# A 2048-round attention kernel: halved statistics, a rewoven opening, spread epilogue rows, a last projection in two parts

## The chip, the cores and the metric

The kernel runs on the eight cores of one Trainium2 chip. Each core works alone: core c has batch c // 4 and one quarter of the 8192 positions as its queries, and computes keys and values of all 8192 positions itself. The metric is the time on the device of the slowest core, in microseconds (us).

## What is computed

Cut to what matters (x is 2 x 8192 x 1024, 16 heads of 64, all latents 512 wide):

```
xn   = layernorm(x)
h    = layernorm(xn) * ln_scale + ln_bias
c_q  = h @ w_down_q.T;  c_kv = h @ w_down_kv.T
q, k = rope(c_q @ w_up_q.T), rope(c_kv @ w_up_k.T)     # per head
v    = c_kv @ w_up_v.T
s    = softmax(q k^T / 8) v  @ w_out.T + xn            # all 8192 keys
f    = xn @ base_w.T + base_b + 2 * sum_e gate_e (xn @ lora_A) lora_B[e]
out  = x + s * silu(f)
```

The softmax is taken without subtracting a maximum; its sums come out of a 65th column of the values.

## The kernel before

**Attention.** The score work is cut into 2048 rounds. A round is one ScalarE instruction (`EX`, line 872, the probs ACTIVATE): the exponential of the scores of 128 keys against 512 queries for two heads, 128 x 1024. TensorE runs the two score matmuls of round i + 2 (`QK`, line 818) behind it, and in every second round sixteen 65-column matmuls (`AV`, line 842) that multiply two rounds of probabilities with the values. Eight rounds are a visit: one block of 1024 keys, one pair of heads, one chunk c of 512 queries. At the end of a visit VectorE adds the 128 x 520 result into the accumulator `accU` (step `SP`, lines 1002 and 1005). There are 8 key blocks (256 rounds each); the first and the last go through the heads within a query chunk, the others through the chunks within a head pair.

**Units.** Everything else of TensorE is a list of units made by `_units`: `T` (transpose a layer-normed tile), `C` and `CQ` (key and query latents), `K` and `Q` (with rope, in two halves per group of four heads), `V` (a value tile for eight heads), `RL`, `GT`, `FB` (router, gates, base projection), `AT` and `O` (transpose and output projection of the epilogue). Each unit writes one of two PSUM banks, 6 and 7, in turn, and VectorE evicts it. A unit has a due round; `_plan` weaves the units' matmuls between the rounds, spread evenly towards the due rounds. Units with due None run before round 0, in the order of the list.

**Order.** `_plan` writes one list of steps. Every engine goes through that list and does its own steps, so the list is each engine's order. Steps that hang on a unit are put in when it ends (`finish`) or some rounds later (`later`). Those that matter here: `X` loads an x tile; `ST` makes the statistics of two x tiles on VectorE (four `bn_stats`, two aggregations, lines 960 to 970); `LN` and `H` on ScalarE or GpSimd make the layer norm; `RS` stores a roped pair of halves to `k_h` or `q_h`, `VS` two value tiles to `v_h`, `KL`, `VL` and `QL` load one head pair's keys, values and queries of a visit back, all of them on SyncE's one queue; a key load waits for the stores of its keys. The staging buffers of roped halves (`rope`) and value tiles (`vst`) are few, so an eviction into one waits until an earlier store from it has landed. `XS` stores a normalised chunk to `xh_h` and `W` loads base weights, from GpSimd's queue. `RT` computes the ratios that the epilogue needs, in one step that goes from VectorE to ScalarE, back and again.

**The beginning.** Before round 0 stand eight `T`, the latents of two chunks, `K`, `Q` and `V` of the first heads, listed in `_units` with due None. Key and value loads are put in as pairs, once both are ready (`data_ready`), and all loads of the opening after the last unit.

**The epilogue.** A query chunk c is complete after its visit with block 7 and the last pair. Then `NO` normalises a tile of 128 rows (lines 1017 and 1019, into what was `xhT`), `AT` transposes it, two `O` units of eight matmuls project it, VectorE multiplies with the gate and adds the prepared residual (lines 1181 and 1184), `OS` stores. `XG` loads half a row tile of x and of the gate, `XA` prepares the residual: one GpSimd instruction (line 1395) and two of VectorE (lines 1054 and 1056). Chunks 0 to 2 have their epilogue woven into later rounds. Chunk 3 has all of it behind round 2047: the tail.

## Time and profile before

| | us |
|---|---|
| median of 3 runs | 2192.91 (2191.35 to 2196.38) |
| profiled execution | 2200.55 |
| its span on the slowest core (core 6) | 2198.9 |
| spans of the eight cores | 2181.5 to 2198.9 |
| ScalarE busy | 1954.5 (89%), of this the 2048 exponentials 1913.0 |
| TensorE busy | 1945.1 (88%) |
| VectorE busy | 912.1 (41%) |
| GpSimd busy | 316.9 (14%) |

Busy shares are averages over stages with different limits, so what bounds the kernel is read stretch by stretch. Times in the rows count from the start of the span. PE is TensorE's matmuls, PEld its weight loads, DVE VectorE, ACT ScalarE, POOL GpSimd, SPq SyncE's queue; PEclk is the clock granted to TensorE as a share of full speed. Idle time of an engine is shown in brackets in front of the instruction that ended it, with what released it.

### The profile page before, as it was taken

How to read it: one execution, taken by the hardware profiler on the slowest of the kernel's cores; microseconds unless marked ns; L12 is line 12 of the kernel's file. 1: busy time of each engine (PE TensorE's matmuls, PEld its weight loads, DVE VectorE, ACT ScalarE, POOL GpSimd, SP SyncE). 2: the span in 40 equal slices, each digit the busy share in tenths (PEclk: the TensorE clock that was granted, in tenths of full speed). 3: DMA queues.
4: the chain of work that ended last, by engine and by line, in shares of the span. 5: the costliest groups of instructions: out<-in, count | busy, mean ns of one | idle time of the engine just before them, and what ended most of it. 6: DMA issues, size and time to landing. Idle time of an engine off the chain costs nothing.

```text
span 2198.9 us, 60462 instructions; the slowest of 8 cores (2181.5 to 2198.9 us)
## 1 busy us (share of the span) xinstructions
PE 1945.1 (88%) x23299; PEld 975.6 (44%) x23664; DVE 912.1 (41%) x1627; ACT 1954.5 (89%) x2201; POOL 316.9 (14%) x144
## 2 busy tenths in 40 slices
PE   3668998999999999999999999999998888986996
PEld 2224444444444444444444444444444444443443
DVE  4556444433444343334434333433432222234566
ACT  3147897999999999999999999999999999996993
POOL 0013122014003101400320130010000000014232
PEclk9889999999999999999999999999999999998998
DMA  7544447332223223222322322233221221245663
GB/s 212 129 132 148 135 148 172 110 94 88 70 77 102 81 71 88 84 79 79 105 69 68 92 86 70 72 76 110 72 70 57 81 81 59 86 125 175 191 200 112
DMA packets 159268, 228.56 MB, mean 104 GB/s; under 512 B 14096, under 2 KB 104208, under 8 KB 157584
## 3 DMA queue, kind: packets, MB, share of 16 engines
q1 hardware_dynamic: 153552, 204.96, 32.2%
q0 software_dynamic: 5440, 19.70, 3.6%
q8 instruction: 200, 3.28, 0.6%
q14 instruction: 76, 0.62, 0.1%
HBM read 171.95 MB, written 59.24 MB: 105 GB/s over the span
## 4 chain that ended last, share of the span: by engine, by line
PE 60%; ACT 17%; DVE 9%; issue 8%; DMA 4%; SPq 1%; POOL 1%; DVEq 0%; another core or an unknown queue 0%; POOLq 0%; ACTq 0%
PE ps L818 22%; PE ps L842 19%; PE ps L801 18%; ACT probs L872 15%; DVE bst L960 2%; DMA ckv<-g_h 1%; DMA k_r<-k_h 1%; DVE accU L1005 1%; DVE rope L1112 1%; DVE rope L1114 1%; PE ps L754 1%; ACT wdkv L926 1%; DVE rope L1122 1%; POOL wkv L1395 1%; SPq L1197 1%
## 5 line engine op out<-in xcount | busy, mean ns | idle before, releaser
L872 ACT ACTIVATE probs<-ps 128x1024 bf16<-128x1024 f32 x2048 | 1913.0, 1125 | 164.9 <-PE ps L818 160.8
L818 PE MATMUL ps<-q_r,k_r 64*128 64x512 bf16 x4096 | 807.1, 388 | 59.7 <-ACT probs L872 33.8
L842 PE MATMUL ps<-v_r,probs 128*128 128x65 bf16 x16384 | 681.8, 194 | 61.2 <-DVE accU L1005 52.1
L842 PEld LDWEIGHTS ps<-v_r,probs 128*128 128x128 bf16 x16384 | 560.3, 98 | 298.1 <-issue 298.1
L818 PEld LDWEIGHTS ps<-q_r,k_r 64*128 64x128 bf16 x4096 | 215.2, 93 | 528.9 <-issue 474.0
L1351 POOL TENSOR_SCALAR h_r<-x_r,st,rr 128x1024 bf16<-128x1024 f32 x56 | 214.8, 3836 | 1168.8 <-PE ps L754 1073.9
L1005 DVE TENSOR_TENSOR accU<-ps,accU 128x520 f32<-128x520 f32 x224 | 156.4, 698 | 328.1 <-PE ps L842 327.4
L1131 DVE CAST vst<-ps 128x512 bf16<-128x512 f32 x128 | 88.1, 691 | 249.3 <-PE ps L801 193.0
L801 PE MATMUL ps<-wkv,ckv 128*128 128x512 bf16 x439 | 136.9, 387 | 22.0 <-issue 12.0
L801 PE MATMUL ps<-ckv,wkv 128*128 128x512 bf16 x432 | 136.5, 390 | 16.5 <-issue 10.9
L801 PE MATMUL ps<-xhT,wdkv 128*128 128x512 bf16 x411 | 129.8, 396 | 13.1 <-issue 8.3
L1108 DVE TENSOR_TENSOR rope<-ps,trig 128x512 bf16<-128x512 f32 x80 | 55.3, 691 | 132.1 <-PE ps L801 107.8
L1112 DVE TENSOR_TENSOR rope<-ps,trig 128x512 bf16<-128x512 f32 x80 | 55.1, 689 | 104.2 <-PE ps L801 91.4
L1097 DVE TENSOR_SCALAR ckv<-ps,vecs 128x512 bf16<-128x512 f32 x64 | 47.9, 749 | 121.4 <-PE ps L801 83.1
L1395 POOL TENSOR_SCALAR wkv<-wdu,st,own 128x512 f32<-128x512 f32 x32 | 73.6, 2303 | 133.5 <-DMA ckv<-g_h 129.0
L1382 POOL DMA_DIRECT2D g_h<-wdkv x32 | 17.3, 540 | 473.3 <-DVE wdkv L1061 473.3
L960 DVE BATCH_NORM_STATS2 bst<-x_r 128x6 f32<-128x512 f32 x128 | 78.9, 678 | 0.0
L801 PE MATMUL ps<-wdu,xhT 128*128 128x512 bf16 x208 | 67.4, 383 | 11.5 <-issue 5.9
L801 PE MATMUL ps<-x_r,xhT 128*128 128x512 bf16 x223 | 65.9, 401 | 11.8 <-DVE xhT L1174 6.3
L754 PE MATMUL ps<-ident,h_r 128*128 128x128 bf16 x512 | 48.8, 226 | 28.1 <-ACT h_r L901 21.8
L1081 DVE COPY xhT<-ps 128x1024 bf16<-128x1024 bf16 x64 | 44.0, 688 | 53.0 <-PE ps L754 52.7
L801 PEld LDWEIGHTS ps<-wkv,ckv 128*128 128x128 bf16 x512 | 32.8, 98 | 72.5 <-issue 66.5
(82 smaller groups left out, 794.8 us busy)
## 6 DMA issues: line engine op xcount, KB each, us to landing
x_r<-xb SPq DMA_DIRECT2D x64, 512.0 KB, 4.3
q_r<-q_h SPq DMA_DIRECT2D x256, 128.0 KB, 3.7
v_r<-v_h SPq DMA_DIRECT2D x112, 264.0 KB, 4.6
k_r<-k_h SPq DMA_DIRECT2D x112, 256.0 KB, 4.5
v_h<-vst SPq DMA_DIRECT2D x64, 264.0 KB, 3.1
k_h<-rope SPq DMA_DIRECT2D x128, 128.0 KB
g_h<-wdkv POOLq DMA_DIRECT2D x32, 256.0 KB, 2.3
wdu<-xb SPq DMA_DIRECT2D x32, 256.0 KB, 4.0
```

Source lines behind the costliest of these rows:

```text
L754: return e.transpose(bank_bf(b)[:, 128 * n:128 * (n + 1)], h_ring(unit[1])[:, 128 * n:128 * (n + 1)], ident[:, :])
L801: return e.matmul(bank(b), lhs, rhs, start=first, stop=last)
L818: mm = e.matmul(bank(2 * (i % 2) + h), k_r[64 * h:64 * (h + 1), ko:ko + 128], q_r[64 * h:64 * (h + 1), qo:qo + 512], start=True, stop=True)
L842: mm = e.matmul(bank(4 + h)[:, 65 * q:65 * (q + 1)], probs[:, po + 128 * q:po + 128 * (q + 1)], v_r[:, vo:vo + 65], start=(k == 0 and q == ...
L872: ins = e.activation(probs[:, p:p + 1024], ps[:, s:s + 1024], AF.Exp, scale=0.125)
L960: ins = e.bn_stats(bst[:, 12 * j + 6 * q:12 * j + 6 * q + 6], x_ring(t)[:, 512 * q:512 * (q + 1)])
L1005: e.tensor_tensor(dst, src, dst, ALU.add).then_inc(sem["spl"], 1)
L1108: e.tensor_tensor(rope[:, 0:512], bank(b), cos, ALU.mult)
L1112: e.tensor_tensor(rope[:, 1024:1536], bank(b), sin, ALU.mult)
L1131: e.tensor_copy(bass.AP(vst, 16 * VP * (n % 2) + 2 * VP * (t % 2), [[32 * VP, 128], [4 * VP, 4], [VP, 2], [1, 64]]), bank(b).rearrange("p ...
L1351: e.tensor_scalar(h_ring(t), x_ring(t), st[:, 2 * t:2 * t + 1], rr[:, t:t + 1], ALU.subtract, ALU.mult).then_inc(sem["hD"], 1)
L1395: e.tensor_scalar(ep_buf(2, n), ep_buf(0, n), st[:, 2 * t:2 * t + 1], own[:, 32 + t:33 + t], ALU.subtract, ALU.mult).then_inc(sem["xnD"], 1)
```

## The change

1. **Statistics in two steps.** `ST` for tile pair p becomes (p, 0) and (p, 1), two `bn_stats` each, the second with the aggregations. In the loop they are put into rounds whose place k within the visit is not 5, 6 or 7, two rounds apart; before, the whole step came at the moment when a unit ended.
2. **Another order of the beginning.** Value tiles 1 to 7 go behind the rope of key chunk 1, and the second pairs of heads of both chunks, with two value tiles of the second half, come before round 0. Halves of `K` and `Q` are woven with `V`, `T`, `C`. Keys and values are loaded on their own conditions, and `loads(0)` is asked after every unit matmul of the opening. Some weight conversions, statistics and table loads move; the first two `XS` wait for scores 4 and 12. Later blocks' units are due six rounds later (18 instead of 24 ahead of the block), the FFN's 14 rounds sooner (1842 instead of 1856).
3. **Epilogue rows spread.** Chunk 0's `XG` start 2 rounds behind its end instead of 10, its `XA` follow five rounds apart instead of one. The two first `NO` of a chunk go one and two rounds behind the visit's end. `RT` becomes four steps four rounds apart (`RT`, `RA`, `RU`, `RB`).
4. **Last projection in two parts.** For chunk 3, the eight heads of pairs 0 to 3 are projected after visit (7, 3, 3), within the loop (`"lo"`: four transposes and four matmuls a unit, the sum of the product and the residual kept in `a`). Behind the loop only the other eight heads are left: `NH` (normalise), `AH` (eight transposes of two row tiles), `CH` (copy on ScalarE), `OH` (four matmuls each into eight banks), `EH` (multiply, add).

The multiplications with the values stay in every second gap.

```diff
 def _units():
+    FFN_DUE = 1842
-    rope("K", 0, 0, None)
-    rope("Q", 0, 0, None)
-    for t in range(4):
-        add(("V", t, 0), None)
...
+                 [("K", 0, 0, 0), ("T", 6), ("K", 0, 0, 1), ("T", 7),
+                  ("C", 1, 0), ("Q", 0, 0, 0), ("C", 1, 1), ("Q", 0, 0, 1),
+                  ("C", 1, 2), ("C", 1, 3),
+                  ("K", 1, 0, 0), ("V", 0, 0), ("K", 1, 0, 1)] +
+                 [("V", t, 0) for t in range(1, 8)] +
+                 [("K", 0, 1, 0), ("V", 0, 1), ("K", 0, 1, 1), ("K", 1, 1, 0),
+                  ("V", 1, 1), ("K", 1, 1, 1)]):
+        add(unit, None)
...
-        t0 = 256 * b - 24
+        t0 = 256 * b - 18
...
 def _plan():
+    def slot(n):
+        while n % 8 in (5, 6, 7):
+            n += 1
+        return n
...
+        if now is not None and step[0] == "ST":
+            later.setdefault(slot(now + 1 + 2 * step[2]), []).append(step)
...
-                add(("RT",))
+                for n, what in enumerate(("RT", "RA", "RU", "RB")):
+                    later.setdefault(slot(now + 4 * n + 2), []).append((what,))
...
     while todo[pos][1] is None:
         matmul(None)
+        loads(0)
...
-    loads(0)
...
-                        for unit in epilogue_units(c):
...
-                                later.setdefault(i + 10 + n, []).append(("XG", n))
-                                later.setdefault(i + 17 + n, []).append(("XA", n))
+                if VIS[v][:2] == (NB - 1, NG - 1 if c < NCH - 1 else 3):
+                    due = (i + 72, i + 72, i + 58, NP - 2)[c]
+                    for unit in epilogue_units(c):
...
+                            later.setdefault(i + 2 + n, []).append(("XG", n))
+                            later.setdefault(slot(i + 9 + 5 * n), []).append(
+                                ("XA", n))
...
-    c = NCH - 1
-    for unit in epilogue_units(c):
...
+    for j in range(2):
+        add(("NH", j))
+    for j in range(2):
+        add(("AH", j))
+        add(("CH", j))
+    for n in range(24, 32):
+        add(("OH", n))
+        add(("EH", n))
+        add(("OS", n))
...
 def build_nc():
+                if cc < 2:
+                    e.wait_ge(sem["QK"], 8 * cc + 4)
                 e.dma_start(out=xh_h[128 * cc:128 * (cc + 1), :],
```

**SyncE, at the end of the opening**, from the first rope store of key chunk 0 on. Before:

```order
L1265 DMA v_h<-vst 128x4x264 x2
L1257 DMA k_h<-rope 4x32x512 x2
L1265 DMA v_h<-vst 128x4x264 x2
L1304 DMA q_r<-q_h 128x512 x2
L1280 DMA k_r<-k_h 128x1024
L1293 DMA v_r<-v_h 128x1056
L1280 DMA k_r<-k_h 128x1024
L1293 DMA v_r<-v_h 128x1056
L1257 DMA k_h<-rope 4x32x512 x4
L1257 DMA q_h<-rope 4x32x512 x2
```

Now:

```order
L1434 DMA q_r<-q_h 128x512 x2
L1387 DMA k_h<-rope 4x32x512 x2
L1410 DMA k_r<-k_h 128x1024 x2
L1395 DMA v_h<-vst 128x4x264 x4
L1423 DMA v_r<-v_h 128x1056 x3
L1387 DMA k_h<-rope 4x32x512 x2
L1395 DMA v_h<-vst 128x4x264
L1387 DMA k_h<-rope 4x32x512 x2
L1410 DMA k_r<-k_h 128x1024
L1387 DMA q_h<-rope 4x32x512 x2
L1434 DMA q_r<-q_h 128x512
```

The value stores (`v_h<-vst`) stood ahead of the key loads (`k_r<-k_h`); now two key loads stand ahead of all of them, and the opening holds two more pairs of key stores.

**VectorE, around one statistics step of the middle** (`L1005`, in the new code `L1096`, is the add into `accU` that ends a visit). Before:

```order
L1097 TENSOR_SCALAR ckv<-ps,vecs 128x512
L1081 COPY xhT<-ps 128x8x128
L960 BN_STATS bst<-x_r 128x6 x4
L965 BN_AGGR st<-bst 128x2 x2
L970 TENSOR_SCALAR t<-st 128x2
L1005 TENSOR_TENSOR accU<-ps,accU 128x520
```

Now:

```order
L1219 TENSOR_SCALAR ckv<-ps,vecs 128x512
L1096 TENSOR_TENSOR accU<-ps,accU 128x520
L1203 COPY xhT<-ps 128x8x128
L1053 BN_STATS bst<-x_r 128x6 x4
L1059 BN_AGGR st<-bst 128x2 x2
L1064 TENSOR_SCALAR t<-st 128x2
L1219 TENSOR_SCALAR ckv<-ps,vecs 128x512
L1096 TENSOR_TENSOR accU<-ps,accU 128x520
```

The `bn_stats` stood directly ahead of an add and now follow one.

**VectorE, at the end of the program.** Before:

```order
L1181 SCALAR_TENSOR_TENSOR ckv<-ps,ckv 128x512
L1184 TENSOR_TENSOR ckv<-ckv,wkv 128x512
L1005 TENSOR_TENSOR accU<-ps,accU 128x520
L1017 RECIPROCAL recs<-accU 128x16
L1019 TENSOR_TENSOR xhT<-accU,recs 128x1024
L1017 RECIPROCAL recs<-accU 128x16
L1019 TENSOR_TENSOR xhT<-accU,recs 128x1024
L1054 SCALAR_TENSOR_TENSOR wkv<-wkv,ckv 128x512
L1056 TENSOR_TENSOR wkv<-wkv,wdu 128x512
```

Now (`L1176` and `L1178` are `XA`, `L1307` and `L1314` the two steps of a first-half output unit, `L1142` and `L1144` `EH`):

```order
L1176 SCALAR_TENSOR_TENSOR wkv<-wkv,ckv 128x512
L1178 TENSOR_TENSOR wkv<-wkv,wdu 128x512
L1307 SCALAR_TENSOR_TENSOR wdu<-ps,ckv 128x512
L1314 TENSOR_TENSOR wkv<-wkv,wdu 128x512
L1096 TENSOR_TENSOR accU<-ps,accU 128x520
L1123 RECIPROCAL recs<-accU 128x16
L1128 TENSOR_TENSOR xhT<-accU,recs 128x512 x2
L1123 RECIPROCAL recs<-accU 128x16
L1128 TENSOR_TENSOR xhT<-accU,recs 128x512 x2
L1142 SCALAR_TENSOR_TENSOR ckv<-ps,ckv 128x512
L1144 TENSOR_TENSOR ckv<-ckv,wkv 128x512
```

The last add into `accU` was followed by the whole epilogue of a chunk, with `XA` steps among it; now the `XA` and the first halves stand ahead of the add, and `NH` and `EH` alone behind it.

## Rows read from the trace of the kernel before

**Rows 1.** Stretches: length, then busy us (instructions) of PE, PEld, DVE, ACT, POOL; PEclk, DMA, GB/s.
```profile
0.00:97.10 97.10, 47.96 (x280) 22.20 (x284) 45.51 (x98) 23.87 (x29) 4.14 (x11) 0.92 0.73 183
97.10:206.00 108.90, 84.85 (x785) 38.20 (x798) 60.25 (x110) 63.17 (x70) 15.30 (x4) 0.90 0.45 127
206.00:420.40 214.40, 191.78 (x2239) 95.54 (x2272) 100.80 (x177) 186.35 (x203) 43.74 (x18) 0.97 0.55 148
420.40:1638.80 1218.40, 1142.45 (x14170) 576.31 (x14393) 477.50 (x835) 1185.86 (x1333) 162.87 (x48) 0.99 0.29 82
...
1955.60:2097.70 142.10, 114.78 (x1445) 59.32 (x1466) 75.20 (x108) 120.39 (x130) 44.66 (x21) 0.94 0.60 176
...
2162.80:2198.90 36.10, 20.09 (x110) 9.60 (x112) 25.74 (x37) 0.02 (x1) 6.72 (x3) 0.81 0.27 98
```

**Rows 2.** SyncE's queue, opening: start, us, line, op, tensors, [idle before <-releaser].
```profile
84.40 1.11 SPq L1257 DMA_DIRECT2D k_h<-rope  x2
...
90.85 0.32 SPq L1280 DMA_DIRECT2D k_r<-k_h  x1
```

**Rows 3.** TensorE's timeline before the first scores.
```profile
66.83 1.02 PE L801 MATMUL ps<-wkv,ckv 128*128 128x512 bf16 x4 [1.23 <-DVE rope L1109]
...
71.47 7.07 PE L801 MATMUL ps<-xhT,wdkv 128*128 128x512 bf16 x31
...
96.47 1.04 PE L818 MATMUL ps<-q_r,k_r 64*128 64x512 bf16 x4 [9.50 <-DMA k_r<-k_h]
```

**Rows 4.** The eight value stores of the opening (line 1265).
```profile
DMA to landing us min/median/max: 2.9/7.6/11.9
```

**Rows 5.** VectorE's groups: line, op, shapes, xcount | busy, mean ns | idle, releasers.
```profile
L1108 DVE TENSOR_TENSOR rope<-ps,trig 128x512 bf16<-128x512 f32 x80 | 55.3, 691 | 132.1 <-PE ps L801 107.8 <-remote 23.1 <-issue 0.4
...
L1019 DVE TENSOR_TENSOR xhT<-accU,recs 128x1024 bf16<-128x1024 f32 x16 | 20.1, 1254 | 1.7
```

**Rows 6.** TensorE's timeline, two rounds with three projection matmuls between.
```profile
226.55 0.66 PE L842 MATMUL ps<-v_r,probs 128*128 128x65 bf16 x16
...
228.54 0.66 PE L842 MATMUL ps<-v_r,probs 128*128 128x65 bf16 x16
```

**Rows 7.** ScalarE's timeline, three long waits for scores.
```profile
129.18 1.02 ACT L872 ACTIVATE probs<-ps 128x1024 bf16<-128x1024 f32 x1 [8.49 <-PE ps L818]
...
138.39 1.02 ACT L872 ACTIVATE probs<-ps 128x1024 bf16<-128x1024 f32 x1 [6.84 <-PE ps L818]
...
378.45 1.02 ACT L872 ACTIVATE probs<-ps 128x1024 bf16<-128x1024 f32 x1 [7.69 <-PE ps L818]
```

**Rows 8.** A visit's end with statistics ahead of it: VectorE, then ScalarE.
```profile
721.79 2.46 DVE L960 BATCH_NORM_STATS2 bst<-x_r 128x6 f32<-128x512 f32 x4
...
726.83 1.94 ACT L872 ACTIVATE probs<-ps 128x1024 bf16<-128x1024 f32 x2 [2.21 <-PE ps L818]
```

**Rows 9.** Chain of waits, 340 to 385 us: the step at 357.68.
```profile
357.68 19.77 DMA k_r<-k_h
```

**Rows 10.** ScalarE's timeline at the ratio step.
```profile
1472.68 0.22 ACT L906 ACTIVATE own<-own 128x16 f32<-128x16 f32 x1 [1.67 <-DVE own L1027]
```

**Rows 11.** The start of the epilogue: ScalarE, then GpSimd.
```profile
2001.00 1.02 ACT L872 ACTIVATE probs<-ps 128x1024 bf16<-128x1024 f32 x1 [16.91 <-PE ps L818]
...
1981.48 15.11 POOL L1395 TENSOR_SCALAR wkv<-wdu,st,own 128x512 f32<-128x512 f32 x6 [1.31 <-DMA ckv<-g_h]
```

**Rows 12.** The tail: VectorE's last add, then TensorE.
```profile
2164.15 0.69 DVE L1005 TENSOR_TENSOR accU<-ps,accU 128x520 f32<-128x520 f32 x1
...
2175.69 6.51 PE L801 MATMUL ps<-x_r,xhT 128*128 128x512 bf16 x16 [6.34 <-DVE xhT L1174]
```

**Rows 13.** VectorE beside GpSimd, the group, and GpSimd's step.
```profile
2059.52 0.91 DVE L1056 TENSOR_TENSOR wkv<-wkv,wdu 128x512 f32<-128x512 f32 x1
...
L1056 DVE TENSOR_TENSOR wkv<-wkv,wdu 128x512 f32<-128x512 f32 x32 | 24.3, 760 | 3.7 <-DVE wkv L1054 0.5
...
2143.95 2.07 POOL L1395 TENSOR_SCALAR wkv<-wdu,st,own 128x512 f32<-128x512 f32 x1 [3.03 <-DMA ckv<-g_h]
```

More of the change, by code:

```diff
@@ L126, with count, weave @@
 COST = {"T": 0.25, "RL": 0.25, "GT": 1.0, "AT": 0.25}
+def count(unit):
+    return 4 if unit[-1] == "lo" else COUNT[unit[0]]
+def weave(a, b):
+    out, n = [], 0
+    for i, u in enumerate(a):
+        out.append(u)
+        while n < len(b) and (n + 1) * len(a) <= (i + 1) * len(b) + 0.5:
+            out.append(b[n])
+            n += 1
+    return out + b[n:]
 def _units():
     todo = []
+    FFN_DUE = 1842
     def add(unit, due):
@@ L181, in _units @@
     for gq in range(4):
-        rope("Q", 2, gq, 128 + 16 * gq - 12)
-        add(("T", 12 + gq), 128 + 16 * gq - 12)
-        add(("C", 2, gq), 128 + 16 * gq - 12)
+        for unit in weave(halves("Q", 2, gq),
+                          [("T", 12 + gq), ("C", 2, gq)]):
+            add(unit, 128 + 16 * gq - 12)
     for m in range(4):
@@ L187, in _units @@
     for gq in range(4):
-        rope("Q", 3, gq, 192 + 16 * gq - 12)
-        add(("T", 16 + gq), 192 + 16 * gq - 12)
-        add(("C", 3, gq), 192 + 16 * gq - 12)
+        for unit in weave(halves("Q", 3, gq),
+                          [("T", 16 + gq), ("C", 3, gq)]):
+            add(unit, 192 + 16 * gq - 12)
     for b in range(1, NB):
-        t0 = 256 * b - 24
+        t0 = 256 * b - 18
         step = 64 if b < NB - 1 else 16
@@ L271, in pull @@
                     add(step)
+                    stored.add(step)
     def soon(now, step):
@@ L275, in soon @@
             add(step)
+            stored.add(step)
         else:
@@ L356, in _plan, with k_ready, v_ready, loads @@
     pos, sub, spent = 0, 0, 0.0
+    stored = set()
+    def k_ready(l):
+        b, g = LOADS[l]
+        return ("RS", 2 * b + 1, g // 2, "K") in stored
+    def v_ready(l):
+        b, g = LOADS[l]
+        return ("VS", 4 * b + 3, g // 4) in stored
+    qloaded, kloaded, vloaded = 0, 0, 0
+    def loads(i):
+        nonlocal qloaded, kloaded, vloaded
+        while qloaded < NV and (qloaded < QR or 8 * (qloaded - QR + 1) <= i):
+            _, g, c = VIS[qloaded]
+            if ("RS", c, g // 2, "Q") not in stored:
+                break
+            add(("QL", qloaded))
+            qloaded += 1
+        def has_slot(l):
+            return (l < len(LOADS) and
+                    (l < 3 or 8 * (LOAD_LAST[l - 3] + 1) + 1 <= i))
+        while (has_slot(kloaded) and k_ready(kloaded) or
+               has_slot(vloaded) and v_ready(vloaded)):
+            if has_slot(kloaded) and k_ready(kloaded):
+                add(("KL", kloaded))
+                kloaded += 1
+            if has_slot(vloaded) and v_ready(vloaded):
+                add(("VL", vloaded))
+                vloaded += 1
     def matmul(now):
@@ L751, in unit_matmul @@
             b = bank_of[unit]
-            first, last = n == 0, n == COUNT[kind] - 1
+            first, last = n == 0, n == count(unit) - 1
             if kind == "T":
@@ L1224, in sync_program @@
             if kind == "WS":
-                for name in ("dq", "uk", "uq", "uv"):
+                for name in (("dq", "uk"), ("uq", "uv"))[step[1]]:
                     staged(name)
```

306 lines of the change are left out of this document (177 added, 129 removed).

## The prediction

> **What bounds the kernel now.** I read the table of stretches first [rows 1]: it cuts the span at the first exponential, after rounds 64, 256, 1536, 1856 and 1984, and at the last exponential. (A round is one probs ACTIVATE, a visit is eight rounds.) In the long middle ScalarE is busy 1185.86 of 1218.40 us: there only 32.5 us can be won. Outside it ScalarE stands still for 97 us before the first exponential, 46 us in rounds 0 to 63, 28 us in rounds 64 to 255, 22 us at the start of the epilogue and 36 us after the last exponential. So the end is set by ScalarE in the middle, and at both ends by whatever keeps it waiting. I then looked, stretch by stretch, at what ends those waits.
>
> The profiled execution took 2200.55 us (span 2198.9, 1.65 around it), 7.64 over the median of the runs, 2192.91. The sum is made against 2200.55 and then lowered by 7.64. A measurement of this kernel can tell about 0.2% (4.4 us) from no change.
>
> **Before the first exponential: +7 us.** Now the last rope of key chunk 1 is stored from 84.40, its load is issued at 90.85, and TensorE, idle for 9.50 us, starts at 96.47 [rows 2, 3]. The change moves four value tiles behind that rope (4.6 us of TensorE, from 66.83 to 71.47 [rows 3]) and one statistics step away from the query projection; I take 6 us, so the rope ends at 78. But SyncE's order, shown above, now has both key loads ahead of all four value stores. A key load waits for the store of its keys, 6.4 us now [rows 2], so the queue stands until 85, and the first value store leaves at 86. The value buffers are two, so the fifth tile's eviction waits for that store: landings took 2.9 to 11.9 us, 7.6 at the median [rows 4]. With 5 us each for the first and third store the value tile that follows is evicted at 98; behind it come a second half of a rope, another pair of halves and a value tile (some 5.5 us at 0.69 an operation [rows 5]), all ahead of the first score matmul on TensorE. That gives 104 for the first exponential. With 2.9 us a store it is 98, with 7.6 it is 108; if SyncE isn't held at all, 95. So +7, ends -2 and +11.
>
> **Rounds 0 to 63: -21 us.** Two rounds with three projection matmuls take 1.99 us of TensorE [rows 6]; four such matmuls took 1.02 us [rows 3], so 0.25 each, and 1.24 for the two rounds without them. Counted in TensorE's order these rounds hold 160 such matmuls before and 145 after (and 18 and 32 small transposes at 0.08): 32 x 1.24 + 160 x 0.25 + 1.4 = 81 us against 79 us. Measured are 108.90 [rows 1]. The 28 us over it are waits: those of 8.49 and 6.84 us [rows 7], where value evictions waited for a store behind two loads of x, go, because two of the second-half value pairs are now stored before round 0 and no ring of stores stands behind x any more. Three undivided statistics (2.46 us and what follows them, [rows 8]) cost up to 3 us each and mostly go. I leave 9 us of waits: 88 us. Ends: 79 (only the work) and 101 (a gain of 8, the one wait removed).
>
> **Rounds 64 to 255: -11 us.** 258 matmuls instead of 272 (3.5 us), 14 fewer transposes (1 us), statistics off the end of a visit (4 us). The wait of 7.69 us at 378.45 [rows 7] ends with a key load that landed after 19.77 us [rows 9], beside four base-weight loads from GpSimd's queue. These loads stay together, since GpSimd runs ahead of the rounds; the layer-norm step in front of them ends some 2.5 rounds sooner against the visits, so I take 2.5 us off that wait. Ends -4 and -15.
>
> **Rounds 256 to 1535: -21 us.** Where a statistics step stands directly ahead of the add into accU that ends a visit, the add waits: at 721.79 four BN_STATS of 2.46 us and their aggregation run in front of it, and ScalarE stops 2.21 us [rows 8]; what TensorE has queued by then costs the next rounds another microsecond or so. DVE's order has that neighbourhood 14 times before and once after. Four of the 14 fall right before the add, at about 3.5 us each: 14 us. The others, further ahead, I put at some 0.3 each: 3 us. The ratio step (RT) stops ScalarE 1.67 us, then again [rows 10]; in four steps it costs its three 0.2 us instructions: -2. Key halves that hit the end of a visit become 13 instead of 19, at about half a microsecond: -2. In all 21 of the 32.5 idle us. If steps only change places, -12; if nearly all idle time goes, -28.
>
> **Rounds 1536 to 1855: +1 us.** The due time 1842 instead of 1856 packs 41.7 matmuls into 32 rounds where 40.5 were: 0.3 us each, partly returned in the empty rounds before 1856. Ends -2 and +4.
>
> **Rounds 1856 to 1983: -16 us.** ScalarE stands 16.91 us until 2001.00, because DVE does eight XA steps in a row, each behind GpSimd's operation (six in 15.11 us), and the add into accU is queued behind them [rows 11]. Now the eight stand five rounds apart and mostly right after an add; GpSimd needs 2.52 us of each 4.6. The 16 loads for them are still issued together, and a key load behind them can now show, up to 2 us. Ends -10 and -18. The cover of that load was the stall itself.
>
> **Rounds 1984 to the end: -1 us.** The tail behind the last add into accU runs from 2164.15 to 2198.9 [rows 12]: 34.1 us after its 0.69. What remains there after the change: a reciprocal and two half-width products (1.6 us, half of the 1.25 us of L1019 each [rows 5]), eight transposes (1.0), ScalarE's copy of 1024 columns (1.0 as the probs one), four matmuls at the low clock (TensorE had 1.2 GHz there, 16 took 6.51 us [rows 12]; 1.6 us), eight pairs of DVE operations at 1.4 us and a little waiting (12 us), the last store (2.9, the shortest of [rows 4]), hops (0.4): 20.5. So -13.6. Against it, rounds 2015 to 2030 get 35 matmuls and 8 transposes, 8 x 1.24 + 8.75 + 0.6 = 19 us against 15 now; and in the last 17 rounds DVE gets 8 output pairs and 6 XA pairs at 1.4 us, two normalisations at 1.0, four half copies at 0.4 and three adds at 0.7: 25 us where the rounds last 15.6. The last add stands behind all of these, +12 us. What is taken off the tail is paid ahead of it. Ends -8 (waits overlap) and +8 (GpSimd late with the last XA).
>
> On the shared port: a DVE add with both inputs in SBUF took 0.91 us beside GpSimd, where the mean of all 32 is 0.76; GpSimd's step took 2.07 alone [rows 13] and 2.52 beside DVE (15.11 for six, [rows 11]). So six steps in the last 17 rounds cost DVE 1 to 3 us, which the range holds. The Trainium skill's page "SBUF — State Buffer" (section "Who interferes with whom") has a DVE instruction with two SBUF inputs and a GpSimd instruction that reads SBUF exclude each other for a whole instruction. By that rule the six steps could hold DVE 6 x 2.07 = 12 us instead; the trace's 0.91 speaks against it.
>
> **The sum.** +7 - 21 - 11 - 21 + 1 - 16 - 1 = -62: 2138.5, and 7.64 less is **2131 us**.
>
> **The rivals.** (a) The forecast, 0.52. (b) The value stores land fast and the end overlaps: first exponential at 95, the end at -8: 9 + 7 less, 2115 us. For it: the shortest landing of 2.9 us; against: the queue order. 0.17. (c) The order of the beginning brings nothing. Both xh_h stores (1 MB each) now wait for scores and leave in rounds 4 and 12, beside x, keys, values and queries; a burst like the one at 357.68 delayed a key load to 19.77 us [rows 9]. Then rounds 0 to 63 stay at 109 us: 2131 + 21 + 7 = 2159 us, the 7 for a second such wait. 0.14. The page "DMA: Bandwidth & Descriptors" of the Trainium skill (section "Issuing engines are not separate DMA queues") says that transfers from all queues run on the same engines and mix; by that rule GpSimd's stores delay SyncE's loads, and the 19.77 us agree. (d) The port holds DVE for whole instructions: +10, 2141 us, 0.05. (e) The statistics don't leave the end of a visit, since a step not yet done is pulled forward by the next tile: -21 becomes -5, 2147 us. Against it: the order shows one such place. 0.06. (f) Slower: SyncE is held at a key load until the store ahead of it lands, and all stores, queries and x behind it wait; one such wait cost 8.49 us [rows 7]. The change wins 62, so from 8 of these waits on (8 x 8.49 = 68) it is slower; with 9 of them 2207 us. Block 0 has 32 key loads, but only 8 wait for new keys. 0.03. (g) Several small returns together, within 0.2%: 0.03.
>
> **How the numbers follow.** The likeliest is 2131. The ends of the seven terms don't fall together; their half-widths (8, 11, 5.5, 8, 3, 4, 8) give 19 us as independent, and some 30 as mostly common, since all rest on one profile. The range 2101 to 2162 takes in (b) to (e) and leaves out (f), (g) and a remainder. Faster 0.94, same 0.03, slower 0.03.
>
> **What would show it.** The first exponential near 104 with SyncE's value stores behind the key loads; rounds 0 to 63 in 80 to 101 us; no DVE statistics longer than 1.3 us ahead of an add; no ScalarE wait of 10 us or more in the epilogue, with XA steps apart; the last 32 rounds 8 to 12 us longer, and some 20 us behind the last add. It is wrong if the first exponential comes before 95, if a new wait over 8 us repeats by visit, or if the middle keeps its 32 us idle.

## The result, and the profile after

The changed kernel takes 2159.69 us (median; 2156.78 to 2160.21), the kernel before 2192.13; the ratio is 0.9846 with a 95% interval of [0.9829, 0.9863]. The forecast was 2131 us, in a range of 2101 to 2162: faster, as said, by 1.5%, and inside the range, but the gain is 32 us where 62 were forecast. That is near the slow end of the range; the terms below show which steps missed. The profiled execution took 2156.78 us (span 2155.2). In run 11 below, four cores had a lower granted clock (0.967 to 0.971) than the others; there only the other four are read.

The changed kernel's stretches, cut at the same rounds as [rows 1]; the columns are the same. The first row ends at the first exponential, the last but one at the last.

```profile
0.00:103.60 103.60, 55.21 (x308) 24.32 (x308) 52.42 (x109) 23.58 (x29) 3.07 (x9) 0.94 0.59 163
103.60:195.20 91.60, 80.27 (x800) 37.59 (x798) 61.86 (x116) 63.30 (x72) 21.46 (x8) 0.94 0.55 171
195.20:406.10 210.90, 194.52 (x2243) 93.79 (x2243) 90.84 (x158) 185.85 (x202) 36.88 (x16) 0.95 0.52 146
406.10:1603.00 1196.90, 1171.64 (x14410) 575.90 (x14409) 483.09 (x845) 1183.42 (x1332) 162.77 (x48) 1.00 0.29 84
1603.00:1924.60 321.60, 292.48 (x3590) 144.44 (x3588) 87.38 (x200) 315.75 (x379) 17.32 (x32) 0.99 0.24 77
1924.60:2048.10 123.50, 116.47 (x1463) 59.19 (x1464) 73.56 (x106) 119.42 (x130) 44.34 (x20) 0.99 0.68 202
2048.10:2130.40 82.30, 72.52 (x792) 35.04 (x790) 56.89 (x89) 62.15 (x65) 27.51 (x13) 0.96 0.51 159
2130.40:2155.20 24.80, 10.91 (x64) 5.55 (x64) 17.83 (x29) 2.05 (x2) 0.00 (x0) 0.81 0.22 85
```

Against the cuts of before, slowest core against slowest core:

| stretch | before | after | difference | forecast (ends) |
|---|---|---|---|---|
| to the first exponential | 97.1 | 103.6 | +6.5 | +7 (-2 to +11) |
| rounds 0 to 63 | 108.9 | 91.6 | -17.3 | -21 (-30 to -8) |
| rounds 64 to 255 | 214.4 | 210.9 | -3.5 | -11 (-15 to -4) |
| rounds 256 to 1535 | 1218.4 | 1196.9 | -21.5 | -21 (-28 to -12) |
| rounds 1536 to 1855 | 316.8 | 321.6 | +4.8 | +1 (-2 to +4) |
| rounds 1856 to 1983 | 142.1 | 123.5 | -18.6 | -16 (-18 to -10) |
| rounds 1984 to the end | 101.2 | 107.1 | +5.9 | -1 (-8 to +8) |
| sum | 2198.9 | 2155.2 | -43.7 | -62 |

Two readings carry most of the table. The first is the middle: ScalarE's exponentials there, before and then after (line, form, count, busy, mean ns, then the idle time ahead of them and what ended it).

```profile
L872 ACT ACTIVATE probs<-ps 128x1024 bf16<-128x1024 f32 x1282 | 1183.0, 1149 | 28.6 <-PE ps L818 28.1
```

```profile
L958 ACT ACTIVATE probs<-ps 128x1024 bf16<-128x1024 f32 x1281 | 1180.1, 1157 | 8.1 <-PE ps L880 8.1
L965 ACT ACTIVATE lnt<-t 128x2 f32<-128x2 f32 x20 | 6.8, 338 | 3.4 <-DVE t L1064 3.4
```

The idle time behind TensorE's scores went from 28.6 to 8.1 us. A new one of 3.4 us came: the layer norm's first step on ScalarE (`L965`) now waits for VectorE's `t`, the last product of the second half of the statistics.

The second is the start of the span. SyncE's queue, then VectorE and TensorE, in the changed kernel (which answers [rows 2, 3]):

```profile
78.61 1.10 SPq L1387 DMA_DIRECT2D k_h<-rope  x2
83.53 0.81 SPq L1410 DMA_DIRECT2D k_r<-k_h  x2
84.44 9.84 SPq L1395 DMA_DIRECT2D v_h<-vst  x4
...
88.64 1.29 DVE L1253 CAST vst<-ps 128x512 bf16<-128x512 f32 x2 [7.53 <-DMA v_h<-vst]
...
89.48 3.57 PE L863 MATMUL ps<-wkv,ckv 128*128 128x512 bf16 x8 [7.20 <-DVE vst L1253]
```

The keys' store leaves at 78.61, the loads of these keys at 83.53, and only then the first value store. Its landing at 88.6 ends a wait of VectorE of 7.53 us ahead of the fifth value tile, and TensorE stands for 7.20 us behind it. The eight matmuls that follow take 3.57 us; at 61.97 us, before the gap, eight of the same shape took 1.89.

### The profile page after: what moved, and what is told of

Its sections match the earlier page's. It is cut to its first block, busy times and chain, and to the rows that moved or that the text cites. A ratio compares the mean times of both kernels' runs of the same rounds, so it can differ in the third digit from the quotient of the medians.

```text
span 2155.2 us, 60920 instructions; the slowest of 8 cores (2146.6 to 2155.2 us)
## 1 busy us (share of the span) xinstructions
PE 1994.0 (93%) x23664; PEld 975.8 (45%) x23664; DVE 923.9 (43%) x1649; ACT 1955.5 (91%) x2203; POOL 313.3 (15%) x144
## 4 chain that ended last, share of the span: by engine, by line
PE 66%; ACT 19%; DVE 6%; issue 5%; DMA 2%; SPq 1%; DVEq 0%; POOL 0%; ACTq 0%; POOLq 0%
PE ps L880 23%; PE ps L863 21%; PE ps L904 21%; ACT probs L958 17%; DMA k_r<-k_h 1%; DVE bst L1053 1%; PE ps L816 1%; DVE rope L1234 1%; DVE accU L1096 1%; DVE rope L1236 1%; ACT wdkv L1018 1%; DMA ckv<-g_h 1%; DVE rope L1244 0%; DMA ident<-ident_bf 0%; ACT gate L1010 0%
## 5 line engine op out<-in xcount | busy, mean ns | idle before, releaser
L904 PE MATMUL ps<-v_r,probs 128*128 128x65 bf16 x16384 | 682.2, 194 | 21.0 <-DVE accU L1096 17.2
L1096 DVE TENSOR_TENSOR accU<-ps,accU 128x520 f32<-128x520 f32 x224 | 156.5, 699 | 372.5 <-PE ps L904 372.4
L863 PE MATMUL ps<-wkv,ckv 128*128 128x512 bf16 x512 | 153.9, 389 | 10.1 <-DVE vst L1253 7.7
L863 PE MATMUL ps<-xhT,wdkv 128*128 128x512 bf16 x512 | 154.2, 389 | 5.6 <-DVE xhT L1203 2.7
L863 PE MATMUL ps<-ckv,wkv 128*128 128x512 bf16 x512 | 154.6, 388 | 4.9 <-DVE rope L1231 3.8
L863 PE MATMUL ps<-wdu,xhT 128*128 128x512 bf16 x256 | 80.0, 385 | 7.1 <-DVE h_r L1279 7.1
L1514 POOL DMA_DIRECT2D g_h<-wdkv x32 | 17.3, 541 | 467.0 <-DVE wdkv L1183 467.0
L863 PEld LDWEIGHTS ps<-xhT,wdkv 128*128 128x128 bf16 x512 | 35.7, 98 | 62.0 <-issue 53.7
```

Source lines behind the costliest of these rows:

```text
L863: return e.matmul(bank(b), lhs, rhs, start=first, stop=last)
L904: mm = e.matmul(bank(4 + h)[:, 65 * q:65 * (q + 1)], probs[:, po + 128 * q:po + 128 * (q + 1)], v_r[:, vo:vo + 65], start=(k == 0 and q == ...
L1096: e.tensor_tensor(dst, src, dst, ALU.add).then_inc(sem["spl"], 1)
```

## Experiments

Each run is the changed kernel with one part edited, except the last, which edits the kernel before, and two that combine edits. Ratios are to the kernel before on the same chip; stretches are of each run's slowest core, and "median core" is the median of its eight.

**1. Value stores ahead of the first key loads.**

```diff
+        def k_first(l):
+            return k_ready(l) and (l > 1 or v_ready(l))
...
-            if has_slot(kloaded) and k_ready(kloaded):
+            if has_slot(kloaded) and k_first(kloaded):
                 add(("KL", kloaded))
```

> The changed kernel, with the first two key loads held back in SyncE's order until the four value stores of the first block have been issued. Theory of the prediction (SyncE's queue stands at the key load, and with it the value stores and the eviction of the fifth value tile): VectorE's wait of 7.53 us ahead of that tile falls below 2 us, TensorE's gap of 7.20 us goes with it, the first exponential comes at 96 to 98 us instead of 103.6, and the whole is 5 to 8 us shorter than the changed kernel. Rival (the stores' own landing of some 4 us, or the amount of work ahead of the first scores, sets the start): first exponential at 101 us or later, the whole within 2 us.

Measured: ratio 0.9819 [0.9785, 0.9852], not to be told from the changed kernel's 0.9846; 2155.5 and 2156.9 us. VectorE's rows, and the stretch of rounds 0 to 63:

```profile
86.17 1.29 DVE L1256 CAST vst<-ps 128x512 bf16<-128x512 f32 x2 [3.60 <-DMA v_h<-vst]
...
130.43 1.29 DVE L1056 BATCH_NORM_STATS2 bst<-x_r 128x6 f32<-128x512 f32 x2 [2.04 <-DMA x_r<-xb]
...
138.61 0.50 DVE L1245 TENSOR_TENSOR rope<-rope 128x512 bf16<-128x512 bf16 x1 [2.14 <-DMA k_h<-rope]
...
99.40:195.80 96.40, 80.53 (x800) 37.91 (x798) 62.27 (x116) 63.50 (x73) 21.11 (x8) 0.95 0.58 164
```

The wait ahead of the fifth value tile falls from 7.53 to 3.60 us, and the first exponential comes at 99.4, 4.2 us sooner. So SyncE did stand at the key load, and that was about half of the wait; the other half is a value store's own landing, as the rival had it, so neither side's figure for the first exponential (96 to 98, or 101 and later) came out. But round 64 begins at 195.8, where it began at 195.2: statistics now wait 2.04 us for an x tile, and a rope 2.14 us for its store behind four x loads. The later start had covered these. The mechanism is shown. Of the 4.1 us that the median core wins at the start, 1.0 is left at round 64 (193.4 against 194.4) and 1.0 at the end of the span (2151.3 against 2152.3), which the whole times can't tell from nothing.

**2. Base-weight loads paced by rounds.**

```diff
                 if name == "base":
                     e.wait_ge(sem["unitM"], unit_done(("Q", 3, 3, 1)))
+                    e.wait_ge(sem["QK"], rounds)
```

Here `rounds` counts the exponentials ahead of the step in the plan. In the changed kernel, GpSimd's queue, the step of the chain of waits and ScalarE's wait were:

```profile
339.81 0.60 POOL L1466 DMA_DIRECT2D wdu<-base_w_p  x1
...
340.93 1.60 POOL L1466 DMA_DIRECT2D wdu<-base_w_p  x3
...
343.48 20.86 DMA k_r<-k_h
...
365.33 1.02 ACT L958 ACTIVATE probs<-ps 128x1024 bf16<-128x1024 f32 x1 [10.99 <-PE ps L880]
```

> The changed kernel, with each of the four base-weight loads on GpSimd's queue held until the scores of the round at which the plan places it, sixteen rounds apart. Theory: the key load that takes 20.86 us is slow because the four 1 MB loads are issued together right ahead of it; the wait of 10.99 us at round 215 falls to 3 us or less and the whole is 8 to 11 us shorter than the changed kernel. Rival (SyncE's own loads and stores around it are enough to delay the key load): the wait stays at 8 us or more, the whole within 2 us.

Measured: ratio 0.9778 [0.9755, 0.9802], 2144.8 to 2150.0 us, some 12 less than the changed kernel. (The expectation calls them 1 MB loads; the trace has four of 512 KB each.) With pacing:

```profile
340.77 0.60 POOL L1466 DMA_DIRECT2D wdu<-base_w_p  x1
...
354.80 0.53 POOL L1466 DMA_DIRECT2D wdu<-base_w_p  x1 [12.89 <-PE ps L880]
...
357.74 4.10 ACT L958 ACTIVATE probs<-ps 128x1024 bf16<-128x1024 f32 x4 [2.43 <-PE ps L880]
```

```profile
197.50:396.90 199.40, 185.06 (x2208) 92.79 (x2243) 90.81 (x158) 185.42 (x202) 36.81 (x16) 0.99 0.55 153
```

The four loads are now 14 to 19 us apart, the wait falls from 10.99 to 2.43 us, and the stretch from 210.9 to 199.4. The loads' own median landing falls from 18.5 to 7.3 us. The burst was the cause of that wait. The Trainium skill's page "DMA: Bandwidth & Descriptors" (section "Issuing engines are not separate DMA queues"), which the forecast used for a rival, agrees with this: GpSimd's loads delayed a load of SyncE's queue.

**3. Statistics undivided.**

```diff
-        if now is not None and step[0] == "ST":
-            later.setdefault(slot(now + 1 + 2 * step[2]), []).append(step)
-        elif now is None and step in hold:
+        if now is None and step in hold:
```

> The changed kernel, with both halves of a statistics step put in at once where the unit ends, as in the kernel before. Theory of the prediction (the statistics ahead of the add that ends a visit are worth 17 of the 21 us gained in rounds 256 to 1535): the stretch of rounds 256 to 1535 grows from 1197 to 1208 to 1216 us, the whole by 11 to 20 us. Rival (the gain of that stretch came from the other due times and the rope halves): it stays below 1202 us, the whole grows by 5 us or less.

Measured: ratio 0.9886 [0.9863, 0.991], 2167.8 to 2173.5 us. Rounds 256 to 1535 take 1213.6 us (median core 1212.2 against 1197.3). VectorE at one visit's end, ScalarE behind it, and ScalarE's group of that stretch:

```profile
659.38 1.27 DVE L1051 BATCH_NORM_STATS2 bst<-x_r 128x6 f32<-128x512 f32 x2
660.82 1.29 DVE L1051 BATCH_NORM_STATS2 bst<-x_r 128x6 f32<-128x512 f32 x2 [0.17 <-DVE bst L1051]
...
662.84 0.70 DVE L1094 TENSOR_TENSOR accU<-ps,accU 128x520 f32<-128x520 f32 x1
...
665.31 1.02 ACT L956 ACTIVATE probs<-ps 128x1024 bf16<-128x1024 f32 x1 [3.22 <-PE ps L878]
...
L956 ACT ACTIVATE probs<-ps 128x1024 bf16<-128x1024 f32 x1282 | 1182.2, 1151 | 27.3 <-PE ps L878 27.1
```

This is [rows 8] again: statistics of 3.5 us directly ahead of the add, and ScalarE stands 3.22 us. Its idle time in the stretch is back at 27.3 us. So 15 to 17 of the 21.5 us won in the middle are the statistics'.

The run showed something else too: rounds 0 to 63 became shorter, 87.3 us (median core 87.5 against 92.8). In the changed kernel ScalarE waits there for the statistics themselves:

```profile
161.36 0.20 ACT L965 ACTIVATE lnt<-t 128x2 f32<-128x2 f32 x1 [3.50 <-DVE t L1064]
...
175.81 0.20 ACT L965 ACTIVATE lnt<-t 128x2 f32<-128x2 f32 x1 [3.37 <-DVE t L1064]
```

The second of these waits is gone with undivided statistics, since `t` is then ready before ScalarE comes to the layer norm; the first stays at 3.50 us. Halving pays where the add waits and costs where the layer norm waits.

**4. The last projection undivided.**

```diff
-                if VIS[v][:2] == (NB - 1, NG - 1 if c < NCH - 1 else 3):
+                if VIS[v][:2] == (NB - 1, NG - 1):
...
-    for j in range(2):
-        add(("NH", j))
...
+    for unit in epilogue_units(NCH - 1):
+        todo.append((unit, None))
+        add(("U", unit, 0, count(unit)))
+        finish(unit, NP)
```

> The changed kernel, with the last chunk's projection undivided behind the last round, as in the kernel before; the rest as changed. Theory of the prediction (what the two parts take off the tail is paid ahead of it): the last 64 rounds go from 81 back to 64 to 68 us, the part behind the last exponential from 25 to 35 to 37 us, the whole between 7 us shorter and 2 us longer. Rival (the two parts are worth some 10 us): the whole grows by 8 to 12 us, because the last 64 rounds stay at 74 us or more for another reason.

The run also puts the due round of chunk 2's epilogue back from 58 to 64 rounds behind its end, since nothing has to follow it in the loop.

Measured: ratio 0.9787 [0.9751, 0.9822], 2147.8 to 2150.6 us, some 10 less than the changed kernel. Rounds 1984 to the end:

```profile
2046.60:2109.70 63.10, 58.84 (x733) 29.94 (x742) 40.33 (x59) 60.74 (x65) 20.32 (x10) 1.00 0.63 188
2109.70:2146.50 36.80, 20.33 (x110) 9.85 (x112) 25.37 (x37) 0.00 (x0) 7.12 (x3) 0.76 0.28 101
```

Up to the last exponential 63.1 us instead of 82.3, behind it 36.8 instead of 24.8 (median cores: 19.5 less, 10.6 more). So the two parts, with the earlier due round that they need, cost 7 to 10 us on the whole. In the changed kernel, stretches (columns as in [rows 1]), VectorE and TensorE near the end read:

```profile
2081.33:2102.14 20.81, 17.77 (x178) 8.35 (x177) 11.85 (x19) 13.70 (x16) 4.65 (x2) 0.92 0.45 133
2104.85:2135.20 30.35, 21.43 (x223) 10.35 (x221) 25.48 (x41) 15.41 (x16) 11.18 (x5) 0.94 0.24 83
...
2086.21 0.68 DVE L1307 SCALAR_TENSOR_TENSOR ckv<-ps,ckv 128x512 f32<-128x512 f32 x1
...
2087.03 0.59 PE L863 MATMUL ps<-x_r,xhT 128*128 128x512 bf16 x2 [3.04 <-DVE ckv L1307]
...
2089.53 1.81 PE L863 MATMUL ps<-x_r,xhT 128*128 128x512 bf16 x4
...
2130.52 0.64 PE L904 MATMUL ps<-v_r,probs 128*128 128x65 bf16 x16 [0.62 <-ACT probs L958]
...
2134.51 0.69 DVE L1096 TENSOR_TENSOR accU<-ps,accU 128x520 f32<-128x520 f32 x1
```

ScalarE is idle 20 of the 82 us. The loss has three places:

- Rounds 2016 to 2029 take 20.8 us where they took 13.3. Here chunk 2's whole output units still run. Their two banks make TensorE wait for an eviction (3.04 us), which VectorE reaches at 2086.21, behind an add, an `XA` step and the first `NO` of the half; the next four matmuls take 1.81 us.
- From round 2030 to the last exponential it is 28.3 us (26.9 to 28.4 over the cores) where it was 17.2. Here the first halves run, with four matmuls a unit. In the second row above, from their first transposes to the last add, VectorE is busy 25.5 of 30.4 us and TensorE 21.4: neither all the time, since TensorE waits for evictions (0.6 to 1.1 us each) and VectorE for matmuls (0.7 to 0.9).
- The last values are multiplied by 2131.2, but VectorE comes to the last add only at 2134.51. It ends 4.8 us behind the last exponential, where it was 2.0.

**5. The old beginning.** The edit puts the list of the kernel before back into `_units`, with its `with_unit`, its paired loads and its table and weight steps:

```diff
-    while todo[pos][1] is None:
-        matmul(None)
-        loads(0)
+    while todo[pos][1] is None:
+        matmul(None)
+    loads(0)
...
-    for unit in ([("C", 0, j) for j in range(4)] +
...
+    rope("K", 0, 0, None)
+    rope("Q", 0, 0, None)
+    for t in range(4):
+        add(("V", t, 0), None)
```

> The changed kernel with the beginning of the kernel before (order of the units up to the queries of chunk 3, key and value loads in pairs behind the last unit of the opening, the xh_h stores without their wait for scores); statistics, epilogue and last projection as changed. Theory of the prediction (the new beginning costs 7 us ahead of the first exponential and wins some 20 in rounds 0 to 63): first exponential at 94 to 97 us instead of 103.6, rounds 0 to 63 in 104 to 109 us instead of 92, round 64 begins 4 to 10 us later than in the changed kernel. Rival (the gain of rounds 0 to 63 is that of the halved statistics): rounds 0 to 63 in 97 us or less and round 64 no later than in the changed kernel.

Measured: 2168.04 us, one run.

```profile
0.00:97.50 97.50, 47.42 (x280) 22.06 (x284) 45.93 (x98) 23.86 (x29) 4.23 (x11) 0.94 0.68 183
97.50:206.20 108.70, 86.21 (x784) 38.58 (x797) 60.61 (x110) 63.02 (x70) 15.33 (x4) 0.90 0.46 132
```

First exponential 6.1 us sooner, rounds 0 to 63 17.1 us longer, round 64 at 206.2 instead of 195.2 (median core 204.5 against 194.4). The theory holds, at the edge of its ranges: the new beginning is worth 10 to 11 us.

**6. XA steps in a burst.**

```diff
-                            later.setdefault(i + 2 + n, []).append(("XG", n))
-                            later.setdefault(slot(i + 9 + 5 * n), []).append(
+                            later.setdefault(i + 10 + n, []).append(("XG", n))
+                            later.setdefault(i + 17 + n, []).append(
                                 ("XA", n))
```

> The changed kernel with the eight XA steps of chunk 0 one round apart from 17 rounds behind its end and the XG loads from 10 rounds behind it, as in the kernel before. Theory of the prediction (eight XA steps in a row hold VectorE and with it the add that ends a visit): a ScalarE wait of 13 to 18 us comes back near round 1883 and rounds 1856 to 1983 take 135 to 142 us instead of 123. Rival (the spread of NO and the later due times removed the wait): no wait above 6 us there, the stretch below 128 us.

Measured: 2171.29 us. Rounds 1856 to 1983 take 136.6 us, and the wait of [rows 11] is back:

```profile
1966.77 1.02 ACT L958 ACTIVATE probs<-ps 128x1024 bf16<-128x1024 f32 x1 [12.62 <-PE ps L880]
```

The theory holds, though the wait is a little under the 13 us expected: 12.62 us lies in the 11.4 to 16.9 us that it took on the cores of the kernel before.

**7. The FFN due at 1856.**

```diff
-    FFN_DUE = 1842
+    FFN_DUE = 1856
```

> The changed kernel with the due round of the FFN's units back at 1856 instead of 1842. Theory (1.2 more matmuls in 32 rounds make the 4.7 us by which rounds 1536 to 1855 grew): that stretch falls from 321.5 to 316 to 318 us, and rounds 1856 to 1983 stay within 2 us. Rival (the growth comes from the spacing of the gate steps): 320 us or more remain.

Measured: 2164.2 us, one run. Median cores: rounds 1536 to 1855 318.9 instead of 321.5, rounds 1856 to 1983 133.5 instead of 122.4. Neither theory: only 2.6 of the 4.6 us by which the median core grew come back, and the epilogue loses 11. VectorE and ScalarE there:

```profile
1940.34 0.69 DVE L1176 SCALAR_TENSOR_TENSOR wkv<-wkv,ckv 128x512 f32<-128x512 f32 x1 [8.17 <-POOL wkv L1527]
...
1955.54 1.02 ACT L958 ACTIVATE probs<-ps 128x1024 bf16<-128x1024 f32 x1 [6.57 <-PE ps L880]
```

The first XG loads wait for the last FFN unit and the stores of its gates, XA for them, and the add for XA. The earlier due time had paid for the spread of the XA steps. Rounds 256 to 1535 came out 5 us shorter in this run (median core 1192.1), and 4 in the fifth (1193.5), where only the places of the units against the visits differ. Of this, 2.1 and 2.5 us are the layer norm's wait for `t`, which falls from 3.4 us to 1.3 and 0.9; why the rest goes is not settled.

**8. The last projection undivided, over eight banks.** The steps `NH`, `AH`, `CH`, `OH`, `EH` take whole rows; the copies `CH` are ScalarE's, where run 4 has them on VectorE:

```diff
-                    due = (i + 72, i + 72, i + 58, NP - 2)[c]
+                    due = (i + 70, i + 64, i + 52)[c]
...
     for n in range(24, 32):
         add(("OH", n))
+        if n in (24, 25):
+            add(("AH", n - 22))
+            add(("CH", n - 22))
         add(("EH", n))
...
-                for k in range(4):
+                for k in range(8):
                     mm = e.matmul(
                         bank(HI_BANK[n - 24]),
```

> The changed kernel with the last chunk's projection undivided behind the last round, but there pipelined over eight banks (four normalisations, eight transposes and a ScalarE copy for each of four row tiles, eight outputs of eight matmuls into eight banks), and with the epilogues of chunks 0 to 2 due 2, 8 and 6 rounds sooner (chunk ends plus 70, 64 and 52). Theory (the two parts cost more ahead of the last add than they save behind it, and the tail of the kernel before was long because it had two banks): the last 64 rounds take 62 to 68 us and the part behind the last exponential 24 to 29 us, so that the whole is 10 to 18 us shorter than the changed kernel. Rival (sixty-four matmuls at the low clock set the tail): the part behind the last exponential takes 33 us or more.

Measured: 2152.67 us, one run (median core's span 10.3 us under the changed kernel's). Behind the last exponential 26.9 us, as expected; the last 64 rounds 72.2, not 62 to 68. VectorE, ScalarE, and TensorE in the tail:

```profile
2061.47 0.69 DVE L1177 SCALAR_TENSOR_TENSOR wkv<-wkv,ckv 128x512 f32<-128x512 f32 x1 [2.58 <-POOL wkv L1528]
...
2064.98 1.02 ACT L964 ACTIVATE probs<-ps 128x1024 bf16<-128x1024 f32 x1 [6.46 <-PE ps L886]
...
2136.57 10.52 PE L944 MATMUL ps<-x_r,xhT 128*128 128x512 bf16 x47
```

The first seven output matmuls take 3.19 us, 0.46 each, but these forty-seven take 10.52 us, 0.22 each, at the full granted clock (1.00). So the rival falls: the low clock holds only at the start of the tail. The loss ahead is a wait of 6.46 us that the earlier due times made: XA isn't ready, and the add stands behind it.

**9 and 10. Together.** Edits 2 and 8 (with `(i + 72, i + 72, i + 60)[c]`), statistics undivided in rounds 0 to 63, the layer norm of pair 5 three rounds later; then the same with edit 1.

```diff
-        if now is not None and step[0] == "ST":
+        if now is not None and now >= 64 and step[0] == "ST":
...
-            ("X", 13): 38, ("LN", 5): 39}
+            ("X", 13): 38, ("LN", 5): 42}
```

> The changed kernel with what the runs so far point to, together: base-weight loads paced by rounds; the last projection undivided over eight banks with the earlier chunks due after 72, 72 and 60 rounds; statistics undivided in rounds 0 to 63 and the layer-norm step of tile pair 5 three rounds later. If the gains add up: round 64 begins 3 us sooner, rounds 64 to 255 take 199 us, the last 64 rounds 61 to 64 us, the part behind the last exponential 26 to 29 us, in all 25 to 32 us less than the changed kernel's 2159.7, that is 2128 to 2135. If one gain is another's cover (a wait that was hidden under one that is taken away shows), 2140 to 2146.

> The same as the run above, with the first two key loads behind the value stores of the first block as well. Theory (in the changed kernel alone, the 4 us won ahead of the first exponential were lost again on statistics that waited for x and on stores behind the x loads; with the statistics undivided the rounds are still set by those loads): within 2 us of the run above. Rival (the loss came from the halved statistics): 3 to 5 us shorter than the run above.

Measured: ratios 0.9679 [0.9651, 0.9706] and 0.9668 [0.9637, 0.9698]; 2125.3 to 2128.2 and 2122.6 to 2129.4 us. Both beat both kernels; the gains add up. The tenth's rounds 0 to 63 (its last 64 rounds take 64.5 us, and what follows the last exponential 26.1):

```profile
99.20:190.90 91.70, 78.61 (x792) 36.83 (x790) 61.14 (x115) 63.22 (x72) 20.40 (x7) 0.96 0.60 169
```

First exponential at 99.2 instead of 103.3 in the ninth, yet round 64 begins at 190.9 against 191.2. On the median core 1.2 of the 2.8 us won at the start are left at round 64 (186.7 against 187.9). With undivided statistics too, the rounds take back more than half of what the start gives. That speaks for the theory, that the loads set these rounds. The whole times speak for the rival: their medians, 2123.8 and 2127.5 us, are 3.7 apart. The intervals can't tell the two kernels apart, so it stays open.

**11. The xh_h stores without their wait for scores.**

```diff
-                if cc < 2:
-                    e.wait_ge(sem["QK"], 8 * cc + 4)
```

> The changed kernel without the new wait for scores ahead of the first two xh_h stores. Theory of rival (c) turned round (holding those two 1 MB stores back moves them beside the loads of rounds 4 to 12; without the wait they run ahead of the first exponential, beside the value stores and key loads): the first exponential comes 1 to 4 us later than 103.6 and rounds 0 to 63 take 1 to 4 us less, round 64 begins within 2 us of 195. If the wait matters for the rounds: round 64 begins 4 us or more away from 195.

Measured: 2171.47 us, one run. On cores 0 to 3: first exponential 102.0 to 103.2 (100.3 to 103.6 in the changed kernel), round 64 at 192.7 to 194.9 (193.3 to 195.2). Of the theory only the last part came out (round 64 within 2 us of 195); the new wait makes no difference that this run can show.

**12. The kernel before, base weights paced.** The edit is that of run 2.

> The kernel before with the base-weight loads held until the scores of the rounds at which the plan places them, as in the second run on the changed kernel. Theory (the same burst makes the 7.69 us wait of round 215 there): that wait falls to 2 us or less and rounds 64 to 255 take 205 to 208 us instead of 213 to 214. Rival (in the kernel before another transfer delays that key load): the wait stays above 5 us.

Measured: 2186.52 us, one run; the stretch from round 64 to round 256:

```profile
204.30:410.00 205.70, 194.98 (x2274) 94.70 (x2272) 100.62 (x177) 186.38 (x204) 43.74 (x18) 0.99 0.55 155
```

205.7 us instead of 214.4. From round 215 to the next it is 0.9 us on all eight cores, as between other rounds (0.9 to 1.3), where it was 7.6 on the median core. The same burst made the wait of [rows 7, 9] in the kernel before.

## Why the prediction was right, and where it missed

- **Before the first exponential**: right, with its main mechanism, and the closeness in part luck. SyncE held at the key load, the value store left at 84.44 (86 in the forecast), the first exponential came at 103.6 (104). But of the two waits for value stores that the sum held only the first came; TensorE's lower clock behind the gap, which the sum didn't have, took up part of the second.
- **Rounds 0 to 63**: right in direction, 91.6 against 88. The two waits of [rows 7] are gone. The step left 9 us of waits; 6.9 us at two layer norms, which it didn't name, are more than half of the 12.6 found (91.6 less 79), and run 3 shows that the halves themselves made the second. So one step had the wrong sign, "Three undivided statistics ... cost up to 3 us each and mostly go": with them undivided these rounds take 87.3 us.
- **Rounds 64 to 255**: missed: 3.5 us, short of the smaller of its ends (4). The failed step is "so I take 2.5 us off that wait". The wait grew to 10.99 us. Before, one base load left at 351.17 and three after a layer-norm step; now the layer norm is done earlier and all four leave in a row, 1 us ahead of the key load. I had read the order of GpSimd's steps rightly and its effect on the burst wrongly. Runs 2 and 12 show the cause on both kernels.
- **Rounds 256 to 1535**: right, -21.5 against -21, and run 3 gives the statistics 15 to 17 us where the sum had 17.
- **Rounds 1536 to 1855**: undersized, +4.8 against +1, beyond its end of +4. The due time makes 2.6 of it (run 7); the rest is open. The term also left out what the due time bought in the epilogue.
- **Rounds 1856 to 1983**: right in its mechanism and a little undersized, -18.6 against -16 (its end was -18); run 6 brings the wait back.
- **The end**: the tail was right (behind the last add 2155.2 - 2135.2 = 20.0 us, 20.5 in the forecast), its price was not. The mis-sized term is "+12 us" ahead of the last add: from round 1984 to the end of the last add it is 2135.2 - 2048.1 = 87.1 us against 2164.8 - 2097.7 = 67.1, so +20. The sum's own parts, 19 less 15 us of TensorE and 25 less 15.6 us of VectorE, come to 13.4, not 12; on the median core the two places grew by 7.6 and 13.3 us. I summed VectorE's work and TensorE's work apart, but they alternate over two banks, and each waits for the other. The sign named for this, "the last 32 rounds 8 to 12 us longer", missed too: they are 17 to 19 us longer. Run 4 shows that the part as a whole loses; whether more banks ahead of the last add would have saved it was not tested.
- **From span to median**: the terms miss by 18 us; another 10.5 come from taking 7.64 off, because the profiled run of before lay above its median. The profiled run of after lies 2.9 below its own. So 7.64 us were taken off as if the gain read from this long execution held for the median one too. Part of the long spans of before are waits that differ by core and that the change removes: before, rounds 0 to 63 differ by 6.0 us among the cores and rounds 1856 to 1983 by 8.6 (the wait near round 1883 took 11.4 to 16.9 us); now they differ by 2.4 and 2.9. On the median core of the two profiled executions the gain is 36.4 us (2188.7 to 2152.3), where the slowest cores give 43.7. That these waits also make one execution longer than the next was not tested. (The half-width of the first term in the range is 6.5 and not 8, which changes nothing in it.)
- **Rivals**: (b) falls: the first exponential came at 103.6 and not 95, and even 99.4 in run 1 paid nothing that the times can tell. (c) falls, although the measured time, 2159.69, is its price of 2159: that is coincidence, since rounds 0 to 63 took 91.6 us and not 109, and run 11 shows no difference by the xh_h stores' wait. (e) falls by the middle's idle time. (f): SyncE was held for 4.25 us ahead of the first scores (the chain of waits has it from 79.20 on, as the store of the keys), and nothing of that size repeats by key load. For (d), VectorE's add and GpSimd's steps in the last rounds:

```profile
2105.98 0.96 DVE L1311 TENSOR_TENSOR ckv<-ckv,wkv 128x512 f32<-128x512 f32 x1
...
2112.45 6.85 POOL L1527 TENSOR_SCALAR wkv<-wdu,st,own 128x512 f32<-128x512 f32 x3 [2.33 <-DMA ckv<-g_h]
```

VectorE's add with two SBUF inputs took 0.96 us beside GpSimd, and three GpSimd steps took 2.28 each. A step of 2.07 us never held VectorE for its whole length, so the exclusive lock that the page "SBUF — State Buffer" of the Trainium skill has ("Who interferes with whom") is not what these rows show.

## What to carry to other kernels

Cost a step that is split or moved together with the consumer of its result: halved statistics freed the add and made the layer norm wait. Work of two engines that hand each other two buffers took longer here than either engine's sum; price such work by a stretch in which they do alternate. Look for more buffers before moving the work elsewhere: here, eight banks and copies on ScalarE took the undivided tail from 36.8 to 26.9 us. A burst of loads that no one needs soon is worth pacing by a consumer's counter, and an earlier start is worth only as much as the next wait behind it lets through.
